# A graph network's last edge layer: all 50 gathers queued ahead of POOL's first scatter to the output, instead of 36

## The chip, the cores and the metric

The kernel runs on one core of one Trainium2 chip. The metric is the time of one execution on the device in microseconds (us). The shown time of the kernel before is 7144.18 us, the median of three runs (7141.27 to 7150.14).

## The reference, cut to what matters

Four graph layers run over N = 100000 nodes of 64 features and E = 50000 edges, sorted by their target node `dst`. After each layer the features are added back and normalised per node. Only the last layer matters here:

```python
f = ssp(edge_attr_64 @ We1 + be1)          # ssp(x) = softplus(x) - log 2
f = ssp(f @ We2 + be2)
h = x @ Wn + bn
agg = segment_sum(h[src] * f, dst, num_segments=N)
out = ssp(agg @ Wc + bc) @ Wo + bo
x = layernorm(x + out)
```

A node that no edge points to has agg = 0, so its output follows from its own features alone. At most half of the nodes are pointed to by an edge.

## The kernel before, in words

**Two kinds of phase.** Features lie turned in SBUF: 64 features of 500 items on the lower 64 partitions, 64 of 500 more on the upper 64. Such a double tile is a node block (100 of them) or an edge pair (50 of them, NQ = 50; 1000 edges each). A dense phase treats each node as if no edge pointed to it and writes its row. An edge phase then computes the right row once more for each run of edges with one target, and these rows take the place of the dense ones. This change touches the last dense phase (P4, tag "d3"), the last edge phase (P3, tag "l3"), and what POOL does beside them.

**Lanes and order.** Each phase runs four lanes with buffers of their own (XS0 to XS3, ROWS0 to ROWS3, and so on). Block or pair q belongs to lane q % 4. Every engine's instructions are written out in one fixed order, woven from the four lanes by the table PACE, so an engine that has to wait in one lane holds up the other lanes behind it. Each lane has one buffer ROWS for finished rows, filled by a copy on VectorE (DVE, `rows_out`, L1365). TensorE turns tiles at L889 (in) and L906 (out), and does the other matmuls at L821.

**Gathers.** An edge pair of P3 needs 1000 rows of 128 floats from the table T3, chosen by index. Only POOL (GpSimd) can gather by index: `gather3(q)` issues 8 indirect DMAs of 125 rows each into BIG2 (`rows_to`, L697) and then `store3(q-1)`, which waits until the gathers of the pair before have landed and stores them to a DRAM buffer of their own, G3 (L775). BIG2 has four slots. Because G3 has room for all 50 pairs, POOL can work far ahead of the compute engines. T3's edge rows are complete when phase P2 is over, so the gathers may begin then, beside P4, which doesn't use them.

**Scatters.** `scatter3(q)` waits for ROWS of the lane and then issues 8 indirect DMAs from ROWS to rows of `out` (L784). Then `scattered(q-1)` waits for the landing of the pair before and raises `rows_free` (L794). The DVE's copy for pair q + 4 waits for that before it may overwrite ROWS. No scatter may start before all of P4's stores to `out` have landed (`wait_phase_done(g, P4)`), since both write the same rows.

**SP's queue.** SP issues the plain DMAs. In P4 it loads two arrays per block (L449, tiles XN and UN) and stores rows to `out` (L464). When all stores of P4 have landed, it starts P3's loads, lane by lane: two parts of G3[q] into BIG1 (L593) and eight loads of 125 KB (L449). One edge pair takes 1.5 MB.

POOL's program for these phases is L796 to L807: 36 gathers (AHEAD3), the wait for P4, and then in turn one further gather and one scatter until the gathers run out, and scatters alone for the rest.

Of the kernel before, what the change touches and what calls it, by code (L numbers as in the profile page):

```python
# [37 lines left out]
NQ = NB // 2  # L38
# [2 lines left out]
LN2 = float(np.log(2.0))  # L41
NEG = -1.0e30
FAR = float(1 << 23)
AHEAD3 = 36
MP, MN = 100, N // 100


# [51 lines left out]
def program(nc, x, xT, src, dst, ea16T, ea64T, w, out):  # L99
    ctx = ExitStack()  # L100
    with ctx:
# [234 lines left out]
        def wait_phase_done(eng, P, stores=True):  # L336

            for l in range(L):
                eng.wait_ge(P.s[l], P.end(l))
                if stores:  # L340
                    eng.wait_ge(P.store[l], 16 * (P.credit + P.stores * P.n(l)))
# [263 lines left out]
        def _(g):  # L605
# [89 lines left out]
            def rows_to(sem_, o, table, index, t_):  # L695

                g.indirect_dma_start(o, None, table, bass.IndirectOffsetOnAxis(index(t_), 0)).then_inc(sem_, 16)  # L697
# [61 lines left out]
            def gather3(q):  # L759

                k = q % L
                if q >= L:
                    g.wait_ge(rows_out3[k], 16 * (q // L))
                for h in range(2):
                    for j in range(J):
                        c = (2 * j + h) * 2 * D
                        rows_to(rows_in3[k], BIG2[k][0:TE, c:c + 2 * D], T3, LASTC, q * J2 + h * J + j)
                if q:
                    store3(q - 1)

            def store3(q):

                k = q % L
                g.wait_ge(rows_in3[k], 16 * J2 * (q // L + 1))
                g.dma_start(G3[q, :, :], BIG2[k][0:TE, :]).then_inc(rows_out3[k], 16)  # L775

            def scatter3(q):

                i, l = q // L, q % L
                free(P3, i, l, "rows")  # L780
                for h in range(2):
                    for j in range(J):
                        c = (h * J + j) * D
                        g.indirect_dma_start(out, bass.IndirectOffsetOnAxis(SCATC(q * J2 + h * J + j), 0),  # L784
                                             ROWS[l][0:TE, c:c + D], None, bounds_check=N - 1, oob_is_err=False)\
                            .then_inc(P3.store[l], 16)
                if q:
                    scattered(q - 1)
# [6 lines left out]

            for l in range(L):  # L796
                g.sem_inc(rows_free[l], 1)
            for q in range(AHEAD3):
                gather3(q)
            wait_phase_done(g, P4)  # L800
            for q in range(NQ):
                if q + AHEAD3 < NQ:
                    gather3(q + AHEAD3)
                elif q + AHEAD3 == NQ:
                    store3(NQ - 1)
                scatter3(q)
            scattered(NQ - 1)  # L807

# [799 lines left out]
```

## Time and profile before

| | us |
|---|---|
| median of three runs | 7144.18 |
| the profiled execution's own time | 7143.21 |
| its span, first to last instruction | 7141.1 |
| outside of the span | 2.1 |
| P4 in the trace: first gather of POOL beside it to the end of the last copy to ROWS | 5653.28 to 6215.07 |
| P3 in the trace: first load to end of span | 6219.25 to 7141.1 |

The granted TensorE clock is given as a share of full speed (2.4 GHz); its mean over the whole span is 0.84. An engine's busy time over a stretch says how full it is, but since each engine keeps a fixed order, a stretch can be slow with no engine full: then the waits and the timeline say which wait ends last. One core runs, so the page of this core is all there is.

### The profile page before, as it was taken

To read this page: it belongs to the slowest core of one execution; us is meant where nothing else is said; L and a number is where in the kernel's file an instruction comes from. 1 tells how busy PE (TensorE), PEld (TensorE's weight loads), DVE (VectorE), ACT (ScalarE), POOL (GpSimd) and SP (SyncE) were. 2 spreads that over 40 slices of the span, in tenths; PEclk is the share of its full clock that TensorE was granted. 3 is DMA by queue.
4 is the path that set the end of the run, shared out by engine and by line. 5 is a ranking of instruction groups with operands and counts; after the bars stand their busy time and mean duration, and the time that the engine had idled before them with its cause. 6 is when DMAs were issued, how large, how long until landed. Compare 5 with 4: busy or idle time off the path is not lost.

```text
span 7141.1 us, 82492 instructions
## 1 busy us (share of the span) xinstructions
PE 5786.0 (81%) x14069; PEld 2394.4 (34%) x14069; DVE 5194.7 (73%) x7922; ACT 3591.8 (50%) x6256; POOL 4766.3 (67%) x3741
## 2 busy tenths in 40 slices
PE   4898889879968988888888875676667798885887
PEld 2444444434422222222222222333333343332333
DVE  3666666657769999999999965777778644474786
ACT  2888888856622222222222222333434477674786
POOL 5888888888877555555444108888888488268887
PEclk9999999989977777777777766777877799997999
DMA  2777777786522111111111104444444499754553
GB/s 66 187 186 187 183 188 187 175 139 118 116 61 37 35 37 36 34 34 34 34 34 34 27 10 102 116 118 118 119 116 119 109 215 215 173 124 106 112 116 76
DMA packets 971366, 755.65 MB, mean 106 GB/s; under 512 B 681089, under 2 KB 880267, under 8 KB 971144
## 3 DMA queue, kind: packets, MB, share of 16 engines
q1 hardware_dynamic: 783944, 598.95, 35.0%
q0 software_dynamic: 187200, 154.72, 11.5%
q14 instruction: 203, 1.66, 0.1%
q8 instruction: 19, 0.31, 0.0%
HBM read 405.02 MB, written 348.00 MB: 105 GB/s over the span
## 4 chain that ended last, share of the span: by engine, by line
PE 27%; DVE 18%; POOL 16%; SPq 16%; issue 15%; ACT 5%; DMA 2%; DVEq 1%; ACTq 0%; POOLq 0%
PE PA L821 17%; SPq L464 9%; PE PB L821 9%; POOL BIG L681 7%; POOL TILE L681 7%; DVE BIG L1318 5%; ACT SQ L1059 3%; SPq L449 3%; DVE XD L1318 3%; SPq L452 2%; POOL out L784 1%; DMA UN<-MB 1%; DVE WD L1344 1%; POOL BIG L697 1%; DVE Y L1344 1%
## 5 line engine op out<-in xcount | busy, mean ns | idle before, releaser
L681 POOL DMA_INDIRECT TILE<-T,MAPV x800 | 1074.9, 1344 | 1186.6 <-issue 1175.9
L1059 ACT ACTIVATE SQ<-SQ 128x500 f32<-128x500 f32 (+2 forms) x1800 | 1094.7, 616 | 185.1 <-DVE H L1544 94.0
L1059 ACT ACTIVATE SQ<-PA,VEC 128x500 f32<-128x500 f32 x950 | 637.8, 671 | 709.6 <-PE PA L821 585.2
L821 PE MATMUL PA<-SQ,AVG 128*128 128x500 f32 x1200 | 695.7, 669 | 50.2 <-ACT SQ L1059 48.0
L697 POOL DMA_INDIRECT BIG<-T,MAPV x400 | 494.7, 1237 | 305.1 <-issue 200.9
L784 POOL DMA_INDIRECT out<-ROWS,SCATI x400 | 538.5, 1346 | 194.9 <-issue 169.9
L697 POOL DMA_INDIRECT BIG<-x,DSTI x400 | 501.8, 1254 | 188.4 <-issue 121.3
L697 POOL DMA_INDIRECT MAPV<-MAP,SRCI x400 | 539.0, 1348 | 123.9 <-issue 121.6
L681 POOL DMA_INDIRECT BIG<-TU,DSTI x400 | 528.5, 1321 | 121.9 <-issue 121.9
L728 POOL DMA_INDIRECT MAP<-MAPV,SCATI x400 | 509.5, 1274 | 122.0 <-issue 115.9
L697 POOL DMA_INDIRECT BIG<-x,SRCI x400 | 502.0, 1255 | 122.0 <-issue 122.0
L1059 ACT ACTIVATE SQ<-PB,VEC 128x500 f32<-128x500 f32 x750 | 498.2, 667 | 156.8 <-PE PB L821 156.1
L1318 DVE TENSOR_TENSOR_SCAN BIG<-PA,CAR,WD 64x500 f32<-64x500 f32 x400 | 502.8, 1257 | 19.5 <-PE PA L821 4.1
L821 PE MATMUL PA<-XD,WALL 128*128 128x500 f32 (+1 forms) x800 | 427.6, 622 | 60.0 <-DVE XD L1318 32.9
L821 PE MATMUL PB<-H,CEN 128*128 128x500 f32 x600 | 364.2, 693 | 65.9 <-DVE H L1355 35.2
L821 PE MATMUL PB<-RW,B 36*128 36x500 f32 (+1 forms) x500 | 331.1, 748 | 85.1 <-DVE BIG L1318 70.6
L821 PE MATMUL PB<-SQ,AVG 128*128 128x500 f32 x700 | 357.5, 621 | 31.1 <-ACT SQ L1059 30.9
L1059 ACT ACTIVATE SQ<-PB 128x500 f32<-128x500 f32 x350 | 202.7, 579 | 319.8 <-PE PB L821 318.1
L821 PE MATMUL PA<-RW,B 36*128 36x500 f32 (+1 forms) x500 | 330.6, 749 | 19.6 <-DVE Y L1318 19.4
L821 PEld LDWEIGHTS PA<-SQ,AVG 128*128 128x128 f32 x1200 | 210.8, 205 | 348.3 <-ACT SQ L1059 210.6
L1059 ACT ACTIVATE RW<-RW 36x1000 f32<-36x1000 f32 (+1 forms) x150 | 155.5, 1036 | 329.7 <-DVE RW L1344 326.7
L821 PE MATMUL PB<-XS,WALL 128*128 128x500 f32 (+1 forms) x400 | 270.9, 767 | 61.9 <-DVE XD L1318 59.1
(278 smaller groups left out, 12123.0 us busy)
## 6 DMA issues: line engine op xcount, KB each, us to landing
T<-ROWS SPq DMA_DIRECT2D x150, 448.0 KB
MA<-MASKS SPq DMA_DIRECT2D x400, 125.0 KB
T<-ROWS SPq DMA_DIRECT2D x300, 112.0 KB
XD<-xT SPq DMA_DIRECT2D x200, 125.0 KB
XG<-BIG POOLq DMA_DIRECT2D x50, 500.0 KB
XN<-H SPq DMA_DIRECT2D x200, 125.0 KB
UN<-MB SPq DMA_DIRECT2D x200, 125.0 KB
MB<-MASKS SPq DMA_DIRECT2D x200, 125.0 KB
```

The lines of the kernel that those rows point to most:

```text
L449: sp.dma_start(o, a).then_inc(P.load[l], 16)
L452: sp.dma_start(o, a).then_inc(P.store[l], 16)
L464: sp.dma_start(o[ps], a[ps]).then_inc(P.store[l], 16)
L681: g.indirect_dma_start(tile[l][0:TE, c:c + cols], None, table, bass.IndirectOffsetOnAxis(index(q * J2 + h * J + j), 0)).then_inc(P.got[l], 16)
L697: g.indirect_dma_start(o, None, table, bass.IndirectOffsetOnAxis(index(t_), 0)).then_inc(sem_, 16)
L728: g.indirect_dma_start(MAP, bass.IndirectOffsetOnAxis(SCATC(t_), 0), MAPV[:, t_, :], None, bounds_check=N - 1, oob_is_err=False).then_inc( ...
L784: g.indirect_dma_start(out, bass.IndirectOffsetOnAxis(SCATC(q * J2 + h * J + j), 0), ROWS[l][0:TE, c:c + D], None, bounds_check=N - 1, oob ...
L821: return t.matmul(o, a, b, start=start, stop=stop)
L1059: a.activation(o(l), in_(l), f, **kw).then_inc(P.s[l], 1)
L1318: d.tensor_tensor_scan(out_(l)[rs, ::step], data0(l)[rs, ::step], data1(l)[rs, ::step], CAR[rs, col:col + 1], op0, op1).then_inc(P.s[l], 1)
L1344: yield from stage(P, i, l, prev, lambda l: d.tensor_tensor(o(l), a_(l), b_(l), op))
```

## The change

POOL makes all 50 gathers, and the store of the last, before it waits for P4's end. After that it only scatters. The gathers, stores and scatters themselves, their number and their order among their own kind stay the same, and no other engine's program is changed.

```diff
-AHEAD3 = 36
...
             for l in range(L):
                 g.sem_inc(rows_free[l], 1)
-            for q in range(AHEAD3):
+            for q in range(NQ):
                 gather3(q)
+            store3(NQ - 1)
             wait_phase_done(g, P4)
             for q in range(NQ):
-                if q + AHEAD3 < NQ:
-                    gather3(q + AHEAD3)
-                elif q + AHEAD3 == NQ:
-                    store3(NQ - 1)
                 scatter3(q)
             scattered(NQ - 1)
```

## Rows read from the trace of the kernel before

**Rows 1.** The page, chain that ended last: shares of the span by engine.
```profile
PE 27%; DVE 18%; POOL 16%; SPq 16%; issue 15%; ACT 5%; DMA 2%; DVEq 1%; ACTq 0%; POOLq 0%
```

**Rows 2.** Busy by stretch: length, PE, PEld, DVE, ACT, POOL (instructions), clock, DMA share, GB/s.
```profile
6391.00:6646.00 255.00, 155.22 (x382) 73.30 (x382) 128.67 (x193) 130.83 (x216) 207.50 (x168) 0.78 0.50 111
6663.00:7086.00 423.00, 369.37 (x1064) 168.09 (x1064) 358.38 (x532) 356.43 (x589) 331.61 (x244) 1.00 0.53 112
```

**Rows 3.** Waits from 6391 to 6650: us in total, times, longest.
```profile
DVE ROWS L1365 <- POOLq L794: 91.0, 10, 10.3
```

**Rows 4.** Timeline of POOL: start, us, [idle before <-releaser]; gathers, stores, scatters.
```profile
5677.39 0.60 POOL L775 DMA_DIRECT2D G<-BIG  x1
...
6115.01 0.59 POOL L775 DMA_DIRECT2D G<-BIG  x1
6219.81 1.23 POOL L697 DMA_INDIRECT BIG<-T,MAPV  x1 [104.21 <-DMA out<-ROWS]
...
6394.86 1.22 POOL L784 DMA_INDIRECT out<-ROWS,SCATI  x1 [0.30 <-issue]
...
6408.74 1.22 POOL L697 DMA_INDIRECT BIG<-T,MAPV  x1 [0.30 <-issue]
...
6642.74 1.23 POOL L784 DMA_INDIRECT out<-ROWS,SCATI  x1 [0.30 <-issue]
...
6966.71 1.19 POOL L784 DMA_INDIRECT out<-ROWS,SCATI  x1 [2.86 <-DVE ROWS L1365]
...
7124.94 1.19 POOL L784 DMA_INDIRECT out<-ROWS,SCATI  x1 [0.30 <-issue]
```

**Rows 5.** Timeline of DVE in P3, copies to ROWS (pairs 0, 2, 6, 8, 17, 18, 49).
```profile
6284.83 0.68 DVE L1365 COPY ROWS<-PA 125x512 f32<-125x512 f32 x1
...
6316.23 0.68 DVE L1365 COPY ROWS<-PA 125x512 f32<-125x512 f32 x1
...
6376.72 0.68 DVE L1365 COPY ROWS<-PA 125x512 f32<-125x512 f32 x1
...
6416.15 0.69 DVE L1365 COPY ROWS<-PA 125x512 f32<-125x512 f32 x1 [10.27 <-POOLq L794]
...
6645.38 0.69 DVE L1365 COPY ROWS<-PA 125x512 f32<-125x512 f32 x1 [4.60 <-POOLq L794]
...
6662.73 0.68 DVE L1365 COPY ROWS<-PA 125x512 f32<-125x512 f32 x1
...
7122.91 0.69 DVE L1365 COPY ROWS<-PA 125x512 f32<-125x512 f32 x1 [1.44 <-PE PA L906]
```

**Rows 6.** Timeline of DVE in P4, copies to ROWS (blocks 0, 15, 79, 98).
```profile
5678.36 0.68 DVE L1365 COPY ROWS<-PA 125x512 f32<-125x512 f32 x1
...
5754.08 0.68 DVE L1365 COPY ROWS<-PA 125x512 f32<-125x512 f32 x1
...
6117.80 0.68 DVE L1365 COPY ROWS<-PA 125x512 f32<-125x512 f32 x1
...
6213.37 0.68 DVE L1365 COPY ROWS<-PA 125x512 f32<-125x512 f32 x1
```

**Rows 7.** Busy by stretch as in rows 2, P4 with and without gathers beside it.
```profile
5754.00:6114.00 360.00, 319.44 (x890) 142.85 (x888) 169.17 (x254) 275.28 (x444) 291.82 (x253) 1.00 0.91 215
6120.00:6210.00 90.00, 86.37 (x245) 38.90 (x243) 46.97 (x71) 75.35 (x123) 0.00 (x0) 1.00 0.59 148
```

**Rows 8.** Waits in P4, from 5900 to 6100 and from 6120 to 6214.
```profile
ACT XS L1175 <- DMA BIG<-XN: 25.1, 24, 2.4
...
ACT XS L1175 <- DMA BIG<-XN: 2.9, 5, 0.8
```

**Rows 9.** Timeline at P3's start: SP's first load, TensorE on pairs 0 and 1.
```profile
6219.25 0.79 SPq L593 DMA_DIRECT2D BIG<-G  x2
...
6230.89 0.70 PEld L889 LDWEIGHTS PA<-IDN,BIG 125*128 125x128 f32 x4 [16.80 <-DMA MB<-ea64T]
...
6242.10 0.23 PEld L889 LDWEIGHTS PA<-IDN,BIG 125*128 125x128 f32 x1 [0.50 <-DMA MB<-ea64T]
```

## The prediction, made before the change was run

> **What bounds the kernel now.** I read the chain of waits first: it is spread over all engines [rows 1], so no engine bounds the whole and each phase has to be read for itself. Next the busy time by stretch. In P3 there are two regimes. From 6391 to 6646 POOL is busy 207.50 of 255 us, and with the 0.30 us that it idles ahead of each of its 168 instructions [rows 2, 4] it has no time left, while DVE and ACT are half idle and TensorE runs at 0.78 of its full clock. From 6663 to 7086 DVE, ACT and PE are busy 84 to 87% at clock 1.00. The waits say what ties the first regime: DVE waits for `rows_free` (L794) ten times, 91.0 us together, ahead of its copy to ROWS [rows 3]. The timeline of POOL shows why. The scatter set of pair 4 begins at 6394.86, the gather set behind it at 6408.74 (13.9 us), and the scatter set of pair 14, the first with no gather behind the one before, at 6642.74 [rows 4]. So ten pairs took 247.9 us, 24.8 each, where the compute engines can make one in 15.1: copies 2 and 6 to ROWS are 60.49 us apart, and copies 18 and 49 keep nearly this pace [rows 5]. After pair 14 POOL scatters alone, faster than rows come; by pair 38 it has caught up and idles 2.86 us waiting for ROWS [rows 4]. From there on, and before pair 8, P3 is bound by the compute engines' woven order.
>
> Ahead of P3 POOL idles: its 36th gather set is out at 6115.01, and the next instruction waits 104.21 us for P4's stores [rows 4]. The change moves work from the tied stretch into this gap.
>
> **The part in P3: what the 14 gathers give back.** Fourteen sets of 8 gathers and a store leave POOL's turn between scatters. A set takes (6115.01 − 5677.39) / 34 = 12.87 us [rows 4], so POOL is freed of 180 us, but the end moves only as far as the compute order lets it. With a scatter set of 12 to 14 us against a pitch of 15.1 us per pair, POOL then never falls behind. Copies 0 to 7 already ran free; the first held-up one is 8 [rows 5]. From pair 2 at 6316.23, sixteen pairs at 60.49 per four put pair 18 at 6316.23 + 241.96 = 6558.2, not at 6662.73: −104.5 us. Of this, 91.0 is the wait itself; the other 13.5 is what TensorE's lower clock in the stretch cost. Its dip there, 0.78 as a mean between the levels 1.2 and 2.4 GHz, goes with PE standing still in the waits; without them I expect 1.00, as in both free stretches around it. Pairs 18 to 49 are unchanged. The last scatter starts 2.0 us after the last copy (7124.94 − 7122.91) and does so after the change. This term could be smaller only if something else holds the copies; the same pace before pair 8, with gathers beside it, and after pair 18, without, says nothing else does.
>
> **The part in P4: what the gathers cost there.** The gathers run on from 6115.6 for 14 × 12.87 = 180.2 us, to 6295.8. Under them P4 still has blocks 80 to 99 to finish. P4's pace is read from its copies to ROWS: blocks 15 to 79, beside the gathers, took 363.7 us for 64, 5.68 each; blocks 79 to 98, beside none, 95.6 for 19, 5.03 each [rows 6]. The DMA share was 0.91 and 0.59 [rows 7], and ACT's wait for the load of XN fell from 25.1 us in 200 to 2.9 us in 94 [rows 8]: the gathers make P4's loads late. So the last 19 blocks lose 19 × 0.653 = +12.4 us, and everything behind, P3's first load included, moves by that. The lower bound is 0: blocks 0 to 15 took 75.7 us, 5.05 each, although gathers ran beside them [rows 6]. The upper one is (0.91 − 0.59) × 95.6 = 31, the gathers' whole share of the DMA engines' time, none of it in idle time. I take 12.4, since the 64 blocks just ahead have the same mix; the fast first 15 stand at the phase's start, ahead of steady stores.
>
> **The part in P3's start.** P3's loads then start at about 6231.7, and until 6299 the gathers run beside them, where before only one set did. The first load took 6230.89 − 6219.25 = 11.6 us with a gather set beside it; the second pair's came another 11.2 us later with hardly any [rows 9]. Both are on the path: TensorE waits for each. So a gather set beside a 1.5 MB load shows as only 0.4 us, and the lower bound is 0; the upper one is that the second load takes double, +11.2. I take +3, near the measured end. Later pairs' loads find slack: TensorE is held by its own order there.
>
> The Trainium skill ("DMA: Bandwidth & Descriptors", section "Queues, rings and completion order") says that every DMA engine serves its queue rows in turn, a packet from each. This speaks against the change, since SP's loads would then share turns with POOL's gathers however urgent they are. P4's rows agree in direction; whether it is half of the turns no row tells. Taken as half, the start of P3 would cost the upper bound, the third rival below.
>
> **POOL's own lateness costs nothing.** The 50th set ends at 6295.8. `store3(49)`, now ahead of the wait for P4, holds POOL until its gathers have landed, with nothing behind it but scatters; this is some 3 us (bounds 0 and 12.9, the time of a whole set, by which such a landing never came late). POOL reaches the first scatter at about 6299, ROWS of pair 0 is ready at 6284.8 + 12.4 + 3 = 6300.2. Even 40 us of lateness would be hidden: the first copy that needs a scatter is pair 4's, 60 us later.
>
> **Sum.** Against the profiled execution's own 7143.2: −104.5 + 12.4 + 3 = −89.1, that is 7054.1. The median of the runs stands 1.0 above the profiled execution, so I predict 7055 us.
>
> **Rivals.**
> 1. P4 and P3's start don't suffer: what is left in P4 is too short for late loads to pile up. For it: the first 15 blocks; against it: 64 blocks at 5.68. Time 7144.2 − 104.5 = 7040.
> 2. POOL bounds P3 to the end, and its 180 us come back whole: then all 50 scatter sets follow each other at the pace of pairs 14 to 49, 482.2 / 35 = 13.8 us. From 6299, 49 × 13.8 + 16 gives a span end at 6991, and a time near 6994. Against it: POOL's idling before pair 38 and the copies at 15.1.
> 3. The loads at P3's start take turns with the gathers: 12.4 + 11.2, and with a further late load of the same size for lane 2 up to 35 in all, so 7063 to 7074.
> 4. Slower: the scatter itself is slow in the first 14 pairs, for what it writes, and the gathers merely lie beside it. Then nothing comes back, and P4 and P3's start still pay: 7144.2 + 15.4 = 7160. It decides from the point where a scatter set of pairs 0 to 13 takes more than 24 us by itself. The trace has 13.9 for pair 4, so this needs the landing, not the issue, to be what DVE waits for, and the pace to change by chance at pair 14.
> 5. The change does nothing: POOL is held ahead of P4's end by full slots of BIG2, and gathers the last pairs as late as before. 36 sets at an even pitch speak against it; 7144.
>
> **Chances.** The forecast (7045 to 7062) 0.72; rival 1 (7038 to 7045) 0.10; rival 2 0.02; rival 3 0.11; rival 4 0.03; rival 5 0.02. The range 7038 to 7074 takes in rivals 1 and 3 and leaves about 0.1 out, rivals 2, 4 and 5 and the far end of the unknown in P4. A measurement of this kernel can tell some 0.2%, 14 us, from no change. Faster 0.95, same 0.02, slower 0.03.
>
> **What would show it.** Right: POOL has no gap between its first gather and the 50th store at about 6299; P4's copies keep 5.7 us to the end, and its last is near 6226; copies to ROWS in P3 are 60.5 us per four from the first to the last, with no wait for L794, and the clock is 1.00 throughout; POOL idles ahead of nearly each scatter set. Wrong: waits of DVE for L794 that remain, a pitch over 15.2 us, a first copy in P3 later than 6310, or a POOL that reaches the first scatter after 6343.

## The result and the profile after

The changed kernel takes 7059.85 us (median of three runs, 7056.81 to 7063.39) against 7144.18. The ratio is 0.9881, with a 95% interval of 0.9858 to 0.9903. Two further series of it gave 0.9869 (0.9852 to 0.9885) and 0.9877 (0.9860 to 0.9893). The gain is 84.3 us, 1.2%, and all three intervals lie below 1. The forecast was 7055, in a range of 7038 to 7074. The profiled execution took 7056.81 us with a span of 7054.3, so 86.4 us less than the one before, where −89.1 was forecast. Lines of code moved up by one ahead of the edited loop and by four behind it (L1365 is now L1361).

The first view is busy time by stretch, with the columns of [rows 2], for the stretch that POOL had tied before and for the one behind it.

```profile
6391.00:6646.00 255.00, 222.86 (x644) 101.72 (x644) 215.76 (x322) 215.63 (x356) 178.09 (x135) 1.00 0.53 114
6663.00:6999.00 336.00, 292.17 (x844) 133.06 (x842) 283.51 (x422) 282.92 (x467) 237.34 (x178) 1.00 0.52 111
```

In the first line DVE is busy 215.76 us instead of 128.67, the clock is 1.00 instead of 0.78, and POOL has 135 instructions instead of 168. The two lines show the same shares: P3 has one regime now. In this stretch no wait of DVE for `rows_free` is left, where [rows 3] had ten.

The next view is POOL's timeline: the first store to G3, the 50th, and the first scatter.

```profile
5680.62 0.60 POOL L774 DMA_DIRECT2D G<-BIG  x1
...
6301.11 0.56 POOL L774 DMA_DIRECT2D G<-BIG  x1 [1.84 <-DMA BIG<-T,MAPV]
6304.47 1.25 POOL L783 DMA_INDIRECT out<-ROWS,SCATI  x1 [2.80 <-issue]
```

The 104 us gap of [rows 4] is gone. The last store waits 1.84 us for its gathers, and the first scatter follows ROWS of pair 0 at once. DVE's copies to ROWS stand beside those of [rows 5, 6]: first blocks 0, 15, 79 and 98 of P4, then pairs 0, 2, 6, 8, 17, 18 and 49 of P3.

```profile
5683.06 0.68 DVE L1361 COPY ROWS<-PA 125x512 f32<-125x512 f32 x1
5758.21 0.68 DVE L1361 COPY ROWS<-PA 125x512 f32<-125x512 f32 x1
6122.58 0.68 DVE L1361 COPY ROWS<-PA 125x512 f32<-125x512 f32 x1
6227.87 0.68 DVE L1361 COPY ROWS<-PA 125x512 f32<-125x512 f32 x1
...
6302.66 0.68 DVE L1361 COPY ROWS<-PA 125x512 f32<-125x512 f32 x1
6334.06 0.68 DVE L1361 COPY ROWS<-PA 125x512 f32<-125x512 f32 x1
6394.53 0.68 DVE L1361 COPY ROWS<-PA 125x512 f32<-125x512 f32 x1
6423.60 0.68 DVE L1361 COPY ROWS<-PA 125x512 f32<-125x512 f32 x1
6558.80 0.68 DVE L1361 COPY ROWS<-PA 125x512 f32<-125x512 f32 x1
6575.94 0.68 DVE L1361 COPY ROWS<-PA 125x512 f32<-125x512 f32 x1
7035.54 0.69 DVE L1361 COPY ROWS<-PA 125x512 f32<-125x512 f32 x1 [1.44 <-PE PA L902]
```

Taking differences between these copies and the old ones splits the whole move of the span, −86.8 us:

| part | before | after | difference | forecast |
|---|---|---|---|---|
| ahead of block 0 of P4 (nothing changed here) | 5678.4 | 5683.1 | +4.7 | 0 |
| P4, blocks 0 to 79 | 439.4 | 439.5 | +0.1 | 0 |
| P4's tail, blocks 79 to 98 | 95.6 | 105.3 | +9.7 | +12.4 |
| block 98 to pair 0 (P3's start) | 71.5 | 74.8 | +3.3 | +3 |
| P3, pairs 0 to 18 | 377.9 | 273.3 | −104.6 | −104.5 |
| P3, pairs 18 to 49, and the end | 478.4 | 478.4 | 0 | 0 |

The forecast of P3 was met to 0.1 us: four pairs take 60.47 us from the first copy on, until only the last few are left, which run faster (the last four 53.4). P4's tail was a little cheaper, and the +4.7 ahead of it is what executions differ by. Over the fourteen traces of all kernels here, block 0's copy lies anywhere from 5675 to 5689 us.

ACT's wait for the load of XN, beside the second line of [rows 8] and over the same stretch of P4's tail, 6120 to 6214:

```profile
ACT XS L1171 <- DMA BIG<-XN: 10.5, 8, 2.4
```

It was 2.9 us in five waits; late loads now last through the tail.

The last view of this part is SP's first load and TensorE's first work on pairs 0 and 1 of P3, beside [rows 9].

```profile
6234.67 1.09 SPq L592 DMA_DIRECT2D BIG<-G  x2
...
6247.81 0.71 PEld L885 LDWEIGHTS PA<-IDN,BIG 125*128 125x128 f32 x4 [19.23 <-DMA MB<-ea64T]
6248.49 0.86 PEld L885 LDWEIGHTS PB<-IDN,BIG 125*128 125x128 f32 x4
...
6259.02 0.23 PEld L885 LDWEIGHTS PA<-IDN,BIG 125*128 125x128 f32 x1 [0.50 <-issue]
```

Pair 0's load takes 6247.81 − 6234.67 = 13.1 us, where it took 11.6. Pair 1 starts 11.21 us behind pair 0, exactly as before, and now the releaser is "issue": in this trace TensorE waits for no load there.

### The profile page after: what moved, and what is told of

Same layout as the page of the kernel before. It is cut to its first block, busy times and chain, and to the rows that moved or that the text cites. A ratio compares the mean times of both kernels' runs of the same rounds, so it can differ in the third digit from the quotient of the medians.

```text
span 7054.3 us, 82492 instructions
## 1 busy us (share of the span) xinstructions
PE 5774.0 (82%) x14069; PEld 2388.5 (34%) x14069; DVE 5194.6 (74%) x7922; ACT 3593.3 (51%) x6256; POOL 4757.5 (67%) x3741
## 3 DMA queue, kind: packets, MB, share of 16 engines
q0 software_dynamic: 187200, 154.72, 11.6%
## 4 chain that ended last, share of the span: by engine, by line
PE 27%; DVE 19%; issue 16%; SPq 15%; POOL 15%; ACT 6%; DMA 2%; DVEq 1%; ACTq 0%; POOLq 0%
PE PA L817 17%; PE PB L817 9%; SPq L463 9%; POOL BIG L680 7%; POOL TILE L680 7%; DVE BIG L1314 5%; ACT SQ L1055 4%; SPq L448 3%; DVE XD L1314 3%; SPq L451 2%; DVE WD L1340 1%; DMA UN<-MB 1%; ACT XS L1171 1%; DVE Y L1340 1%; DVE H L1340 1%
## 5 line engine op out<-in xcount | busy, mean ns | idle before, releaser
L817 PE MATMUL PB<-RW,B 36*128 36x500 f32 (+1 forms) x500 | 329.4, 744 | 85.5 <-DVE BIG L1314 70.5
L1055 ACT ACTIVATE SQ<-PB 128x500 f32<-128x500 f32 x350 | 202.8, 579 | 323.9 <-PE PB L817 323.4
```

What stands on the lines that cost most here:

```text
L817: return t.matmul(o, a, b, start=start, stop=stop)
L1055: a.activation(o(l), in_(l), f, **kw).then_inc(P.s[l], 1)
```

## The experiments

Four of the kernels leave out or shorten gathers or stores; what they are read for is their time alone. All numbers of P4 and P3 in the following are differences between copies to ROWS in the profiled execution, as above. The program for P3 needs 733.3 us from copy 0 to copy 49 when nothing holds it (732.9, 733.4 and 733.5 in the three traces of the changed kernel). "Lateness" is the start of the first scatter minus the copy of pair 0.

| kernel | P4, 15 to 79 | tail, 79 to 98 | lateness | P3, 0 to 49 | median | ratio (95%) |
|---|---|---|---|---|---|---|
| before | 363.7 | 95.6 | 1.7 | 838.1 | 7144.18 | |
| changed | 364.4 | 105.3 | 1.8 | 732.9 | 7059.85 | 0.9881 (0.9858 to 0.9903) |
| changed, second | 366.8 | 106.3 | 7.4 | 733.4 | 7054.18 | 0.9869 (0.9852 to 0.9885) |
| changed, third | 362.7 | 104.8 | 9.8 | 733.5 | 7052.51 | 0.9877 (0.9860 to 0.9893) |
| 43 ahead | 364.4 | 105.5 | 1.7 | 761.5 | 7081.58 | 0.9904 (0.9887 to 0.9920) |
| last 14 behind P4 | 362.5 | 94.3 | 125.2 | 812.5 | 7120.13 | 0.9958 (0.9942 to 0.9975) |
| last 14: stores only | 365.6 | 112.8 | 2.1 | 733.3 | 7058.73 | 0.9877 (0.9861 to 0.9894) |
| last 14: nothing | 365.1 | 96.1 | 1.8 | 732.8 | 7039.87 | 0.9853 (0.9838 to 0.9868) |
| small stores | 323.9 | 95.7 | 70.0 | 757.2 | 7019.27 | 0.9828 (0.9813 to 0.9843) |
| short gathers | 354.0 | 102.4 | 24.3 | 733.5 | 7040.34 | 0.9863 (0.9847 to 0.9879) |
| stores in four parts | 327.7 | 97.3 | 146.9 | 834.9 | 7106.14 | 0.9950 (0.9933 to 0.9966) |
| 42 ahead, 8 spread | 361.7 | 103.4 | 1.8 | 757.3 | 7077.17 | 0.9909 (0.9894 to 0.9924) |
| 40 ahead, 10 spread | 365.5 | 99.8 | 2.1 | 774.2 | 7102.17 | 0.9941 (0.9927 to 0.9954) |
| 45 ahead, 5 spread | 361.9 | 104.8 | 1.8 | 733.3 | 7049.41 | 0.9873 (0.9856 to 0.9889) |

**Is the gain the same for each set, or is there a slack?** The first edit is half of the change.

```diff
-AHEAD3 = 36
+AHEAD3 = 43
```

> The kernel before with 43 gather sets ahead of P4's wait instead of 36, the last 7 in turn with the first 7 scatter sets. Theory (slack): ROWS lets POOL fall some 45 us behind before DVE waits, and each gather set between scatters costs POOL 12.9 us of which 4 a pair are not to be had; in the kernel before the first held-up copy was that of pair 8. So with 7 sets only copies 8 to 10 are held, some 25 to 35 us in P3, and P4's tail costs some 8 us. Time near 7040 + 30 + 8 + 4 = 7080. Rival (each set costs the same wherever it lies, 84 / 14 = 6 us): half of the way, 7102. Rival (only the last set to move brings the gain): 7140 or more.

Measured: 7081.58 us. DVE waited for `rows_free` three times, 24.5 us, at the copies of pairs 8 to 10:

```profile
6434.81 0.69 DVE L1365 COPY ROWS<-PA 125x512 f32<-125x512 f32 x1 [10.26 <-POOLq L794]
6460.33 0.69 DVE L1365 COPY ROWS<-PA 125x512 f32<-125x512 f32 x1 [8.79 <-POOLq L794]
6482.71 0.69 DVE L1365 COPY ROWS<-PA 125x512 f32<-125x512 f32 x1 [5.47 <-POOLq L794]
```

Half of the moved sets brought three quarters of the gain, so the sets are not alike. Seven sets between scatters cost P3 761.5 − 733.3 = 28.2 us, 4 each; the seven more of the kernel before cost 76.6, 10.9 each, of the 12.9 that a set takes. The first few are hidden, and the later ones are paid nearly in full.

**How much lateness of POOL is hidden?**

```diff
             wait_phase_done(g, P4)
+            for q in range(AHEAD3, NQ):
+                gather3(q)
+            store3(NQ - 1)
             for q in range(NQ):
-                if q + AHEAD3 < NQ:
-                    gather3(q + AHEAD3)
-                elif q + AHEAD3 == NQ:
-                    store3(NQ - 1)
                 scatter3(q)
```

> 36 gather sets ahead of P4's end, the other 14 behind it, and only then the first scatter. Nothing lies beside P4's tail, and no gather lies between scatters. Theory (slack of ROWS): P4's tail is as in the kernel before; POOL reaches the first scatter some 180 us after P4's end, at about 6401, 115 us after ROWS of pair 0 is ready; some 45 us of that are hidden by the four ROWS buffers, 70 to 75 us are not, and after that P3 runs at 15.1 us per pair with no wait. P3's start pays 3 us. Time 7144 - 104.5 + 72 + 3 = 7115. Rival (no slack: each us of POOL's lateness counts): 7144 - 104.5 + 115 = 7155. Rival (POOL's sum of work counts alone, 180 us of idling ahead of it bring nothing): about 7144.

Measured: 7120.13 us. POOL's first scatter came 125.2 us after ROWS of pair 0, and DVE waited once:

```profile
DVE ROWS L1364 <- POOLq L794: 77.8, 1, 77.8
```

P3 took 812.5 us, 79.2 more than free; 46.0 of the lateness were hidden. Two kernels below, run for another reason, give the same figure: with small stores 70.0 − 23.9 = 46.1, with stores in four parts 146.9 − 101.6 = 45.3. With the same 14 sets beside P3's start as in the changed kernel, the time from P4's last copy to pair 0 was 68.1 us, against 70.5 in the kernel before. So 14 sets beside P3's start cost it no more than the one set that the kernel before has there. What one set costs it is read below.

**What do the sets cost P4's tail?** In the first of two kernels the last 14 sets have no gathers, but keep their stores.

```diff
-                for h in range(2):
+                for h in range(2 if q < 36 else 0):
...
-                g.wait_ge(rows_in3[k], 16 * J2 * (q // L + 1))
+                g.wait_ge(rows_in3[k], 16 * J2 * min(q // L + 1, 9))
```

> The changed kernel, but the gathers of pairs 36 to 49 are left out; their stores to G3 remain and write what BIG2 holds. This is the return in P3 without the cost of the gathers in P4's tail and P3's start. Theory (contention of the gathers costs 13 us, read from the changed kernel's trace as 9.7 in P4's tail and 3.3 at P3's start): copies to ROWS in P4's tail at 5.0 to 5.1 us per block but for some blocks beside the 14 stores, first copy of P3 some 70.5 us after P4's last, P3 unchanged at 60.5 us per four; time 7060 - 13 = 7047, no lower than 7040. Rival (P4's tail ran slower for another reason than the gathers): as the changed kernel, 7060.

Missed: 7058.73 us, the changed kernel's time. With no gathers between them, POOL issued the 14 stores in a row, each as soon as a slot's last store had landed, within some 26 us, and P4's tail took 112.8 us, more than with the full sets. The expectation had allowed for "some blocks beside the 14 stores" and put no price on them. The second kernel takes them out as well.

```diff
-                g.dma_start(G3[q, :, :], BIG2[k][0:TE, :]).then_inc(rows_out3[k], 16)
+                ps = slice(0, TE if q < 36 else 1)
+                g.dma_start(G3[q, ps, :], BIG2[k][ps, :]).then_inc(rows_out3[k], 16)
...
-                    sp.dma_start(BIG1[l][ps, :], G3[q, ps, :]).then_inc(P3.load[l], 16)
+                    sp.dma_start(BIG1[l][ps, :], G3[l, ps, :]).then_inc(P3.load[l], 16)
```

> The changed kernel, but pairs 36 to 49 are neither gathered nor stored (one row of 4 KB stands in for each store), and P3 loads G3 of pairs 0 to 3 for all its pairs. This is the return in P3 with nothing at all of the 14 sets beside P4's tail and P3's start. Theory (it is the sets' DMA traffic, stores as much as gathers, that slows P4's tail): blocks 79 to 98 in 95 to 96 us as in the kernel before, not 105 to 106 as in the changed one and not 113 as with the 14 stores in a burst; P3 733 us; time 7057 - 10 = 7047. Rival (P4's tail is slow for something else in the changed program): 105 us, 7057.

Measured: 7039.87 us, tail 96.1 us as in the kernel before. This is the return without the cost. The price of the 14 sets, some eight of which lie beside the tail, is thus 9 to 10 us in the tails of the traces. The medians differ by 13 to 20 us, but the intervals of the ratios overlap, so the tails are what shows it.

**Gathers or stores?** The same change of the store for all pairs from 4 on, with all gathers made:

```diff
-                g.dma_start(G3[q, :, :], BIG2[k][0:TE, :]).then_inc(rows_out3[k], 16)
+                ps = slice(0, TE if q < L else 1)
+                g.dma_start(G3[q, ps, :], BIG2[k][ps, :]).then_inc(rows_out3[k], 16)
```

> The changed kernel with all 50 gather sets, but of each store to G3 from pair 4 on only one row of 4 KB instead of 500 KB; P3 loads G3 of pairs 0 to 3 for all its pairs. It halves the sets' DMA bytes and leaves POOL's issues as they are. Theory A (bytes of both kinds count alike): P4's blocks 15 to 79 at 5.35 us instead of 5.68, some 343 us for the 64, tail 79 to 98 some 100 us; time 7057 - 28 = 7030. Theory B (the stores alone slow P4, since a burst of stores without gathers cost 17 us): 5.05 us per block, 323 us and 96 us, time 7010. Theory C (the gathers alone, by their many short reads): 364 us and 105 us, time 7057.

Measured: 7019.27 us; P4 ran at 5.06 us per block under full gathers. Theory B gave the pace. The time was 9 us over theory B's 7010, which had left out that P3 would be ready 70 us ahead of POOL: 23.9 us of that were not hidden. The busy time by stretch, this kernel, P4:

```profile
5754.00:6070.00 316.00, 310.75 (x874) 140.25 (x874) 167.12 (x251) 269.07 (x438) 256.81 (x219) 1.00 0.85 191
```

191 GB/s lies below the 215 of [rows 7], so the sum of bytes could still be the cause: a ceiling near 215. The counterpart cuts the gathers instead.

```diff
+                n_ = 2 * D if q < L else 8
...
-                        rows_to(rows_in3[k], BIG2[k][0:TE, c:c + 2 * D], T3, LASTC, q * J2 + h * J + j)
+                        rows_to(rows_in3[k], BIG2[k][0:TE, c:c + n_], T3 if q < L else
+                                T3.rearrange("n (a b) -> (n a) b", b=8), LASTC, q * J2 + h * J + j)
```

> The changed kernel, but from pair 4 on each gathered row is 32 bytes instead of 512 (the indices point into the same table seen as short rows), while the stores to G3 stay at 500 KB. POOL's issues stay. It is the counterpart of the run with small stores: the sets' bytes are halved from the other side. Theory (a ceiling of the DMA engines near 215 GB/s: P4 alone wants 151 GB/s, full sets 80, together 231, so P4 is slowed to 215 - 80 = 135, 5.6 us per block; with half the bytes 191 is under it): P4's blocks 15 to 79 at 5.05 to 5.15 us, 323 to 330 us, tail 96 us, time near 7020. Rival (stores as such slow P4, whatever the sum): 364 us and 105 us, 7057.

Measured: 7040.34 us, 5.53 us per block, tail 102.4. Both expectations missed; by P4's pace the rival, that stores slow it whatever the sum, was the nearer. Same stretch and columns:

```profile
5754.00:6070.00 316.00, 286.21 (x800) 128.32 (x799) 152.68 (x229) 247.72 (x400) 256.35 (x220) 1.00 0.78 181
```

With less traffic (181 GB/s) and a lower DMA share (0.78), P4 is slower than in the line above. The ceiling falls; of the 0.65 us per block, 0.5 remain when the full stores remain, so 0.15 goes with the gathers' bytes. ACT's wait for the load of XN, from 5900 to 6060, points the same way: first the kernel before, then short gathers, then small stores.

```profile
ACT XS L1175 <- DMA BIG<-XN: 19.3, 17, 2.4
...
ACT XS L1172 <- DMA BIG<-XN: 18.5, 17, 2.4
...
ACT XS L1172 <- DMA BIG<-XN: 4.2, 5, 1.2
```

That left two ways: the stores' bytes, or their coming 500 KB at once.

```diff
+                        if q and j % 2:
+                            store3(q - 1, h * 2 + j // 2)
-                if q:
-                    store3(q - 1)
...
-                g.dma_start(G3[q, :, :], BIG2[k][0:TE, :]).then_inc(rows_out3[k], 16)
+                ps = slice(32 * part, min(32 * part + 32, TE))
+                g.dma_start(G3[q, ps, :], BIG2[k][ps, :]).then_inc(rows_out3[k], 16)
```

> The changed kernel, each 500 KB store to G3 cut into four of 32, 32, 32 and 29 rows, one after every second gather of the next set. It adds 3 issues of 0.9 us to each set, so a set takes 15.6 us instead of 12.9 and the last ends near 6435, some 135 us later than in the changed kernel; with P3 ready at 6285 or earlier, about 90 us or more of this are not hidden by the ROWS buffers, so the whole is slower, near 7145. What it is for is P4's pace, blocks 15 to 79. Burst theory (the 500 KB queued at once hold up P4's loads): 5.05 to 5.2 us per block, 323 to 333 us. Rival (it is the stores' bytes, which now come at 12.9 / 15.6 of their rate): 0.65 x 0.83 = 0.54 us per block is left of the slowing, 5.57, 356 us.

Measured: P4 at 5.12 us per block, 327.7 us for the 64. POOL's sets took 14.6 us (four parts 3.65 us apart), so the stores' bytes came at 0.88 of the old rate, by which the rival would have had 5.60. The stretch, and ACT's wait for XN's load from 5900 to 6060, where the kernel before has 19.3 us:

```profile
5754.00:6070.00 316.00, 308.71 (x869) 139.38 (x868) 165.53 (x248) 267.43 (x435) 262.94 (x260) 1.00 0.87 217
```
```profile
ACT XS L1174 <- DMA BIG<-XN: 7.1, 10, 1.2
```

The DMA engines move 217 GB/s, as much as in [rows 7], and P4 is much faster. So the sum of the traffic is not what slows it. What the four kernels have in common with their pace is the store: whole, P4 is slow; small or in parts, it is fast. The loads beside whole stores come late, and in a fixed order each late load holds every lane.

Two limits of this reading stand in the same traces. First, 5.12 is a mean of two paces: blocks 20 to 50 took 5.00 us each, blocks 50 to 79 took 5.27, both beside 217 to 218 GB/s. The kernel before has 5.66 and 5.74 there, the one with small stores 5.00 and 5.13. So parts leave a price too, which comes later. And whole stores do not cost from the first one on: blocks 0 to 15 took 5.0 to 5.1 us in all fourteen traces. What is used up until then was not looked at, and whether parts would keep their pace in a longer phase is not shown. Second, each part has 32 rows, and whether that has a share beside the smaller size was not separated. A whole store is at least not confined to a few DMA engines: in the trace with short gathers its 125 packets of 4096 bytes, one a row, are through in 2.3 to 3.4 us, with 16 to 20 of them under way at the height of each (24 stores, 5754 to 6070).

The whole took 7106 us, since POOL was late by 146.9 us. The expectation's 7145 missed: the last set ended at 6394, not near 6435, and the faster P4 was not counted in it.

**Can a part of the sets go back between scatters?** POOL idles ahead of most scatters of the changed kernel, so a version was tried with 42 sets ahead and 8 far apart in P3, one with 40 and 10, and one with 45 and 5.

```diff
-AHEAD3 = 36
+AHEAD3 = 42
+GATHER_AT = (2, 6, 10, 14, 18, 23, 28, 33)
...
             for q in range(NQ):
-                if q + AHEAD3 < NQ:
-                    gather3(q + AHEAD3)
-                elif q + AHEAD3 == NQ:
-                    store3(NQ - 1)
+                if q in GATHER_AT:
+                    gather3(AHEAD3 + GATHER_AT.index(q))
+                    if q == GATHER_AT[-1]:
+                        store3(NQ - 1)
                 scatter3(q)
```

> 42 gather sets ahead of P4's wait, the last 8 one by one ahead of scatter sets 2, 6, 10, 14, 18, 23, 28 and 33. POOL idles 1.5 us a pair in P3 of the changed kernel and may lag 45 us, so 8 sets of 12.9 us find room there. Theory (slack): DVE never waits for L794, P3 stays at 733 us, and P4's tail is free of gathers from about 6200 on, which gives back 2 to 4 us: time 3 us below the changed kernel's. Rival (a gather set between scatters costs P3 its 7.5 us wherever it stands): 60 - 4 = 56 us above the changed kernel, 7113.

> As the one with 42, but 40 gather sets ahead and the last 10 ahead of scatter sets 1, 4, 7, 11, 15, 19, 23, 27, 31 and 36. Theory (slack): 10 sets take 129 us, of which the slack up to pair 38 holds some 57 + 45 = 102; so DVE waits for L794 for 0 to 25 us in the second half of P3, and P4's tail gives back 5 to 6 us: between 6 us below and 20 us above the changed kernel. Rival (costly wherever they stand): 7130.

Both slower than the changed kernel, 7077.17 and 7102.17 us. In the traces DVE waited 18.9 us in three waits, the first at pair 27, and 34.2 in five:

```profile
DVE ROWS L1366 <- POOLq L795: 18.9, 3, 11.4
```
```profile
DVE ROWS L1366 <- POOLq L795: 34.2, 5, 11.3
```

The expectation added up the room to pair 38 and forgot two things: the room has to be there at each set, and what POOL still lags at the end is paid in full. The span ended 29.2 and 36.5 us after the last copy, not 18.3 to 18.8 as in the changed kernel. The room is 46 us at once and some 1.4 a pair. The 1.4 is an estimate: a pair takes 15.1 us, and POOL alone made one in 13.8 from pair 14 to 49 and in 13.5 from pair 14 to 38 [rows 4]. To be back at no lag by the end, the room is only some 50 × 1.4 = 70 us, five sets.

> 45 gather sets ahead of P4's wait, the last 5 ahead of scatter sets 4, 12, 20, 28 and 36. With 42 ahead and 8 spread, DVE waited 18.9 us and POOL's lag of 11 us at the end was paid in full: 50 pairs give POOL room for some 50 x 1.4 = 70 us, and 5 sets of 12.9 us are 65. Theory: no wait for L794, P3 at 733 us, the end of the span 18 to 20 us behind the last copy; P4's tail as in the changed kernel, nothing beside the first loads of P3: 0 to 3 us below the changed kernel, which a measurement may not tell. Rival (any gather between scatters costs its 7.5 us): 37 us above it.

> The changed kernel once more, on the chip of the version with 45 ahead, to compare the two: 7054 to 7060.

Measured in one series: 7049.41 us and 7052.51 us. No wait for `rows_free`, P3 733.3 us, the end 18.8 us after the last copy, as expected; the changed kernel's 7052.51 lies 1.5 us under what was expected of it. The intervals of the two ratios lie over each other nearly whole, so this version is not shown to be better. The repeat in the first series,

> The changed kernel itself, again, beside the others on one chip. Every theory: 7055 to 7065, P4's tail (blocks 79 to 98) some 5.5 us per block, P3 from the first to the last copy 732.9 us.

gave 7054.18 us, 0.8 under its range, with P4's tail (5.6 us per block) and P3 about as expected.

## Why the prediction was right

**P3, −104.5 forecast, −104.6 in the trace.** The step was to take the pitch from copies that nothing held, and to count from the last free one to the first free one after the tied stretch. That POOL was freed of 180 us did not matter, and rival 2 (6994 us) is refuted: POOL idles before scatters now. Rival 4 (7160) and rival 5 (7144) fall with the time itself. The split of the 104.5 into 91.0 of waits and 13.5 for the lower clock was argued only. The runs say more on the 13.5. In each of the seven kernels in which DVE waits for `rows_free`, P3's time over 733.3 us is 1.2 to 2.1 us per wait more than the waits themselves, whether a wait is short or long. Ten waits of 91.0 us in the kernel before go with 13.8 us on top; with small stores it is one wait and 1.3 us on top, with stores in four parts one wait and 2.1:

```profile
DVE ROWS L1362 <- POOLq L794: 22.6, 1, 22.6
...
DVE ROWS L1364 <- POOLq L795: 99.5, 1, 99.5
```

So the 13.5 is a price per wait, of getting going again. Whether it is the clock, which falls to the lower level around or just after each wait (0.78 as the mean in [rows 2]), or the woven order, which has to fill up again, no run separates.

**P4's tail, +12.4 forecast, +9.7 measured** (9.3 to 10.7 over three traces of the changed kernel). The place and sign were right, and the term was a quarter too large. The reason given, the gathers, was not the whole: the kernel with full gathers and small stores has a free P4. The prediction bounded the term by the DMA share of the sets, (0.91 − 0.59) of the time, as if traffic were the price; the stores in four parts show 0.87 of share and 217 GB/s at a small part of the price. [rows 6] already had a sign of this: the first 15 blocks ran free beside full sets, which neither the traffic nor the size of a store explains by itself. The size came out near because it was taken from the neighbouring stretch, which had the same stores at the same pace, and not from the mechanism; so far it was luck. The rule of the Trainium skill ("DMA: Bandwidth & Descriptors", section "Queues, rings and completion order"), that an engine serves its queues a packet from each in turn, fits a load that is drawn out while a big store is served. But by itself it says nothing on what the size of a store does, and no run here shows in what order an engine took the packets of the two queues.

**P3's start, +3 forecast, +3.3 in the first trace: misread, and the size partly luck.** From P4's last copy (block 99) to pair 0 it was 73.8, 70.2 and 71.7 us in the three traces of the changed kernel, and 70.5 in the kernel before. Two steps of it grew in all three. SP's first load of P3 came 5.5 to 5.8 us after P4's last copy instead of 4.9, and pair 0's load, from there to TensorE's first work on it, took 12.6 to 13.1 us instead of 11.6. Together that is 1.8 to 2.4 us. The rest of the way to pair 0's copy takes anything from 52.0 to 54.9 us over the fourteen traces, with sets beside it or without, and made the 3.3 of the one trace and the −0.2 of another.

The step that failed is the reading of [rows 9]: that TensorE waits for pair 1's load too, so that the 11.2 us between the pairs are the time of a load with hardly any gather beside it, and a set costs such a load 0.4 us. The 0.50 us ahead of pair 1 has the same length with the releaser "issue", and the 11.21 us stayed: it is the order on TensorE. (In the second trace of the changed kernel the load did come late, and the distance was 11.76.) What a load of a pair takes with no set beside it is shown by four kernels that have none there (stores only, nothing, 42 and 40 ahead): 9.0 to 9.3 us. Here is the one with nothing:

```profile
6228.19 0.77 SPq L592 DMA_DIRECT2D BIG<-G  x2
...
6237.15 0.71 PEld L886 LDWEIGHTS PA<-IDN,BIG 125*128 125x128 f32 x4 [14.12 <-DMA MB<-ea64T]
```

The other ten traces have 10.9 to 13.1 us. So sets beside this load cost it some 2 to 4 us, not 0.4, and the kernel before already paid over 2 of them; this is why the change added so little. Rival 3's extra 11.2 us did not come.

**POOL's lateness.** "Even 40 us of lateness would be hidden" was right: 45 to 46 us were hidden, three times, and with short gathers 24.3 us of lateness cost nothing. In the second and third trace of the changed kernel POOL was 7.4 and 9.8 us late, and P3 took no longer.

**Rival 1** (7040, no cost in P4) was the right price for what it says: the kernel in which the last 14 sets are left out took 7039.87, though its four runs lie from 7033.55 to 7049.79. What it claimed, that the tail would not suffer, is refuted.

The 5 us between forecast and first median are mostly not in the change: in the trace 4.7 us lie ahead of P4's block 0. The three series gave ratios of 0.9881, 0.9869 and 0.9877, that is 7050 to 7059 on a base of 7144.

## What to carry to other kernels

When a queue does two kinds of work, ask for each stretch how far it may lag before someone waits, and read that from the first held-up instruction. Work put into it is free up to this lag and paid nearly in full beyond it, and what is left of the lag at the end is paid too. The gain of taking work out is the distance between the two stretches that ran free, not the time that the work took. Before moving DMA work beside a phase that is fed by loads, look at how much is queued at once, not only at the share and the GB/s.

## What was not expected of the hardware

- A store of 500 KB per 12.9 us slowed a phase of small loads from 5.03 to 5.53 us per block beside short gathers (181 GB/s in all), and to 5.68 beside full ones (215 GB/s). The same bytes in four parts, at 0.88 of the rate, left it at 5.12 (217 GB/s): 5.00 at first, 5.27 later.
- Fourteen such stores within some 26 us, with no gathers, cost P4's tail 17 us (112.8 against 95.6). The full sets, some eight of which lay beside the same tail, cost 9.7.
- Gathers of 125 rows of 512 bytes, eight per 12.9 us, cost the same phase nothing that shows while the stores are small: 5.06 us per block, against 5.03 with nothing beside it.
- The load of the first edge pair, 1.5 MB, took 9.0 to 9.3 us with no gather set beside it and 10.9 to 13.1 us with sets.
